# Adjacency kernel on eight cores: units 2 and 3 are dealt to both row blocks in turns, as units 0 and 1 already are

## The chip, the cores and the metric

The kernel runs on the 8 cores of one Trainium2 chip, each with its own 1024 rows of the result. The metric is the device time of the slowest core in microseconds. The cores do not talk to each other.

## The reference, cut to what is computed

`x` is 8192 x 128, `adj` is 8192 x 8192 and sparse with no negative entry in this data, and all arithmetic is float32.

```python
pos = (adj > 0);  neg = (adj < 0)
node = concat([pos @ x, neg @ x], axis=1) @ node_weight + node_bias
edge = (adj @ x) @ edge_weight + edge_bias
out  = layernorm(x + relu(node) + edge)
```

## The kernel before

**Tiles and units.** A core's 1024 rows are two blocks `b` of 512 rows. For each block the 8192 nodes are 64 tiles of 128 nodes: a tile is 128 x 512 float32 of the transposed adjacency (256 KB), node group `k` against the 512 rows of block `b`. Four tiles are a unit (1 MB), and there are 32 units `g`. `work_order` sets their order: (0,0), (1,0), (0,1), (1,1), (0,2), (1,2) and so on up to twelve units, then the rest of block 0 and the rest of block 1. `tiles_of` says which tiles a unit holds. Units 0 and 1 are different from all others: their tiles take turns between the blocks (b 0 and k 0, b 1 and k 0, b 0 and k 1, b 1 and k 1, and so on), so each node group is used twice in a row. Unit 2 holds block 0 with k 4 to 7, and unit 3 block 1 with the same k.

**What a tile costs.** Matmuls are made exact by splitting: ScalarE (ACT) rounds a tile into `adj_hi` (`round_adj`, L378), VectorE (DVE) writes the 0/1 `mask` (`mask_positive`, L441) and the rest `adj_lo` (`split_adj`, L448). `x` is split in the same way into `x_hi` (ACT, `round_x`, L363) and `x_lo` (DVE, `split_x`, L433). TensorE (PE) then runs five matmuls per tile, each 512 columns wide: the mask against x_hi and x_lo into `mask_ps[b]`, adj_hi against x_hi and x_lo and adj_lo against x_hi into `edge_ps[b]`. The four accumulators are four banks.

**Pieces.** `HEAD = [4, 4, 4, 2, 2]` says in how many pieces each of the first five units is loaded and worked on: units 0 to 2 tile by tile, units 3 and 4 two tiles (512 KB) at a time; later units come whole. `X_PIECES` says the same of x: two pieces of one node group (64 KB), three of two groups (128 KB, x pieces 2, 3 and 4), which together are the core's own rows `x_own`, then pieces of four groups through a ring `x_stage`. In units listed in `X_BY_PIECE` each x piece is loaded and split just ahead of the adjacency piece that first needs it (between `mask_positive` and `split_adj` on DVE, before `round_adj` on ACT); for the others, x is split behind the last piece of the unit before. PE works units 0 to 2 with `tile_by_x` (L656 to L664) and the others with `times_mask` and `times_adj` (L599, L600, L610, L611, L615).

**Order.** Each engine has one program written out in order; semaphores count pieces. Loads go out on the queue of SyncE (SP), in program order; the very first adjacency tile goes out on ACT's queue. Nine bfloat16 matmuls on zeros (L646) warm up TensorE before the first tile. At the end the last block is projected, normalised and stored by SP and ACT.

Of the kernel before, what the change touches and what calls it, by code (L numbers as in the profile page):

```python
# [31 lines left out]
P = 128  # L32
COLS = 512
TILES = 4
WIDE = TILES * COLS
RAW_RING = 7
SPLIT_RING = 3
MASK_RING = 2
X_RING = 3
EPS = 1e-5  # L40
NEG_SCALE = -(2.0 ** 64)
MIXED = 6
HEAD = [4, 4, 4, 2, 2]
WARM_UP = 9
X_PIECES = [P, P, 2 * P, 2 * P, 2 * P] + [4 * P] * 14
X_BY_PIECE = (0, 1, 2)


def work_order(blocks, units):
# [19 lines left out]

def tiles_of(g, order):  # L70

    if g < 2:
        return [(t % 2, g * TILES // 2 + t // 2) for t in range(TILES)]
    b, u = order[g]
    return [(b, u * TILES + t) for t in range(TILES)]
# [13 lines left out]
def adj_resnorm(nc, adj, x, params, out):  # L89
    BLOCKS, UNITS = adj.shape[0], adj.shape[1]  # L90
    F = P
    SUBS = COLS // P
    ALL = BLOCKS * UNITS
# [8 lines left out]
    SPLIT_FROM = ALL - SPLIT_RING  # L102


    order = work_order(BLOCKS, UNITS)
    pieces = head_pieces
# [5 lines left out]
    def piece(g, i):  # L112

        return through(g) - len(pieces(g)) + i + 1
# [10 lines left out]
    def x_needed(g, t):  # L125

        return sum(unit < g or unit == g and tile <= t for unit, tile in x_first)

    with ExitStack() as stack:
# [11 lines left out]
        x_hi = sbuf("x_hi", [P, X_TOTAL], F32R)  # L141
        x_lo = sbuf("x_lo", [P, X_TOTAL], F32R)
        raw = sbuf("raw", [P, RAW_RING, WIDE], F32)
        adj_hi = sbuf("adj_hi", [P, SPLIT_RING, WIDE], F32R)
        adj_lo = sbuf("adj_lo", [P, SPLIT_RING, WIDE], F32R)
        mask = sbuf("mask", [P, MASK_RING, WIDE], F32R)
# [20 lines left out]
        mask_ps = [psum(f"mask_ps_{b}", [P, COLS], F32) for b in range(BLOCKS)]  # L167
        edge_ps = [psum(f"edge_ps_{b}", [P, COLS], F32) for b in range(BLOCKS)]
# [13 lines left out]
        raw_loaded = [semaphore(f"raw_loaded_{slot}") for slot in range(RAW_RING)]  # L182
# [6 lines left out]
        x_lo_ready = semaphore("x_lo_ready")  # L189
        negatives_added = semaphore("negatives_added")  # L190
        hi_ready = semaphore("hi_ready")
        lo_ready = semaphore("lo_ready")
        mask_ready = semaphore("mask_ready")
        mask_used = semaphore("mask_used")
        split_used = semaphore("split_used")
# [26 lines left out]
        def cols(t0, t1):  # L222
            return slice(t0 * COLS, t1 * COLS)

        def x_tile(xs, k):
            return xs[:, k * F:(k + 1) * F]
# [23 lines left out]

        def arrivals(g):

            halved = sum(n <= g and n % RAW_RING == g % RAW_RING for n in (ALL, ALL + UNITS))
            return 16 * (g // RAW_RING + (g % RAW_RING >= len(HEAD)) + halved)

        def wait_unit(engine, g, i):
# [5 lines left out]
        def x_due(g, i):  # L262


            if g in X_BY_PIECE:
                t0, t1 = pieces(g)[i]
                return range(x_needed(g, t0 - 1), x_needed(g, t1 - 1))
            if i == len(pieces(g)) - 1 and g + 1 < ALL and g + 1 not in X_BY_PIECE:
                return range(x_needed(g, TILES), x_needed(g + 1, TILES))
# [8 lines left out]
        @block.sync  # L278
        def _(sp):
            def load_x(n):  # L280
                if n < X_HEAD:
                    sp.dma_start(x_raw(n), x_source(n)).then_inc(x_head_loaded[n], 16)  # L282
                    return
                if n - X_HEAD >= X_RING:

                    sp.wait_ge(x_lo_ready, n - X_RING + 1)
                sp.dma_start(x_raw(n), x_source(n)).then_inc(x_loaded[(n - X_HEAD) % X_RING], 16)

            def load_unit(g):
                if g >= RAW_RING:  # L290

                    sp.wait_ge(negatives_added, sum_of(g - RAW_RING) + 1)
                sp.dma_start(raw[:, g % RAW_RING], adj_source(g, 0)).then_inc(raw_loaded[g % RAW_RING], 16)

            def load_in_pieces(g):
                for i, (t0, t1) in enumerate(pieces(g)):
                    if (g, i) == (0, 0):
                        continue
                    if g in X_BY_PIECE:
                        for n in x_due(g, i):  # L300
                            load_x(n)
                    sp.dma_start(raw[:, g, cols(t0, t1)], adj_source(g, i)).then_inc(head_loaded[piece(g, i) - 1], 16)  # L302

            def store(b, s0, s1, nth):
                sp.wait_ge(normed_ready, nth)
                sp.dma_start(out[b, :, s0 * F:s1 * F], normed[:, s0:s1].rearrange("p s f -> p (s f)")).then_inc(stored, 16)

            for n in x_due(0, 0):
                load_x(n)
            for g in range(ALL):  # L310
                if g not in X_BY_PIECE:
                    for n in range(x_needed(g - 1, TILES), x_needed(g, TILES)):
                        load_x(n)
                if g < len(HEAD):
                    load_in_pieces(g)
                else:
                    load_unit(g)
                if g == PARAMS_BEHIND:

                    sp.dma_start(params_sb[:].rearrange("p n f -> p (n f)"), params).then_inc(params_loaded, 16)  # L320
                if g == FIRST_DONE + STORE_AT:
                    store(*rounds[0], 1)
            for n in range(1, len(rounds) - 1):
                store(*rounds[n], n + 1)


            sp.wait_ge(flag_ready, 1)
            with sp.If(sp.value_load(none_negative[0:1, 0:1]) == 0):
                for k in range(ALL):
                    g = ALL + k  # L330

                    sp.wait_ge(mask_used, through(g - MASK_RING))
                    b, u = divmod(k, UNITS)
                    if u == 0:

                        for half in range(2):
                            sp.dma_start(raw[:, g % RAW_RING, cols(2 * half, 2 * half + 2)].rearrange("p (n w) -> p n w", n=2),
                                         adj[half, 0].rearrange("(n b p w) -> b p n w", n=2, b=2, p=P)[b]).then_inc(
                                raw_loaded[g % RAW_RING], 16)
                    else:  # L340
                        n = len(pieces(order.index((b, u))))
                        sp.dma_start(raw[:, g % RAW_RING].rearrange("p (n w) -> p n w", n=n),
                                     adj[b, u].rearrange("(n p w) -> p n w", n=n, p=P)).then_inc(
                            raw_loaded[g % RAW_RING], 16)
                for n, span in enumerate(again):
                    store(*span, len(rounds) + n)
                sp.wait_ge(stored, 16 * (len(rounds) + len(again)))
            sp.wait_ge(stored, 16 * len(rounds))

        @block.gpsimd  # L350
        def _(pool):
            pool.memset(eps_sb[:], EPS).then_inc(constants_set, 1)
            pool.memset(ones[:], 1.0).then_inc(constants_set, 1)
# [6 lines left out]
        def _(act):  # L360
# [4 lines left out]
            def add_up_negatives(n):  # L365
                g0, g1 = SUMS[n]
                slots = raw[:, g0 % RAW_RING:g1 % RAW_RING + 1].rearrange("p g w -> p (g w)")
                act.wait_ge(lo_ready, through(g1))
                act.activation(slots, slots, ACT.Relu, scale=NEG_SCALE,  # L369
                               accum_out=neg_sums[:, n:n + 1]).then_inc(negatives_added, 1)  # L370
# [20 lines left out]
            for g in range(ALL):  # L391
# [6 lines left out]
                for i in range(len(pieces(g))):  # L398
                    if g in X_BY_PIECE:
                        for n in x_due(g, i):  # L400
                            round_x(n)
                    round_adj(g, i)
                    if g not in X_BY_PIECE:
                        for n in x_due(g, i):
# [189 lines left out]
        def _(pe):  # L594
# [68 lines left out]
                pe.wait_ge(lo_ready, piece(g, i))  # L663
                pe.matmul(edge_ps[b][:], x_tile(x_hi, k), lo, start=False, stop=False).then_inc(split_used, 1)  # L664

            for g in X_BY_PIECE:
                for i in range(len(pieces(g))):
                    tile_by_x(g, i)
            for g in range(len(X_BY_PIECE), SPLIT_FROM):
                for i, (t0, t1) in enumerate(pieces(g)):  # L670
                    b, k = tiles_of(g, order)[t0]
                    pe.wait_ge(x_lo_ready, x_needed(g, t1 - 1))
                    pe.wait_ge(mask_ready, piece(g, i))
                    times_mask(mask_ps[b], mask[:, g % MASK_RING], t0, t1, k)
                    pe.wait_ge(hi_ready, piece(g, i))
                    times_adj(edge_ps[b], g, t0, t1, piece(g, i), first=k == 0,
                              last=(b, k + t1 - t0) == (0, UNITS * TILES)).then_inc(split_used, 1)
                if g == FIRST_DONE + PROJECT_AT:
                    pe.wait_ge(params_loaded, 16)
                    project_node(0)  # L680
                    project_edge(1)
# [44 lines left out]
            with nc.body("pe_negatives", valid_engines=[pe.engine]):  # L726
                for k in range(ALL):
                    g = ALL + k
                    b, u = divmod(k, UNITS)
# [59 lines left out]
```

## Time and profile before

| what | value |
|---|---|
| median of 3 runs | 163.69 us (162.99 to 165.43) |
| the profiled execution's own time | 164.92 us |
| its span on the slowest core, core 6 | 163.1 us |
| spans of the eight cores | 160.2 to 163.1 us |
| PE busy in that span | 155.0 us (95%) |
| DVE busy, ACT busy | 133.4 us (82%), 134.4 us (82%) |
| DMA, mean over the span | 237 GB/s |

The time of an execution is longer than the span of its slowest core, here by 1.8 us, since the span runs from the first to the last instruction of a core. A busy PE is a PE with a matmul in flight; matmuls overlap, so the distance from one start to the next says more than their length.

### The profile page before, as it was taken

The numbers are of one execution on the slowest core, as the hardware profiler recorded it, in microseconds if no ns is written. First come the engines' busy times: TensorE is split into PE (matmuls) and PEld (weight loads), VectorE is DVE, ScalarE is ACT, GpSimd is POOL, SyncE is SP. The second block draws the span as 40 slices with busy tenths as digits, with TensorE's granted clock in tenths as the row PEclk, the third lists the DMA queues.
The fourth block names the chain that finished last, engine by engine and source line by source line (L and its number), as shares of the span: only waits on it lengthen the run. The fifth ranks groups of instructions, "written<-read, shape, count | busy, mean of one in ns | idle before, by whom it ended". The sixth has DMA issues, their size and how long they took to land.

```text
span 163.1 us, 1962 instructions; the slowest of 8 cores (160.2 to 163.1 us)
## 1 busy us (share of the span) xinstructions
PE 155.0 (95%) x723; PEld 127.4 (78%) x723; DVE 133.4 (82%) x146; ACT 134.4 (82%) x126; POOL 0.8 (0%) x8
## 2 busy tenths in 40 slices
PE   7879999999999999999999999999999999999960
PEld 2557888888888888888888888888898888889950
DVE  0779999999899999998998887787798985974660
ACT  4558579999999999999999989889889399976310
POOL 1000000000000000000000000000000000000000
PEclk9999999999999999999999999999999999999998
DMA  5899999999998999999899777756996791100001
GB/s 104 236 324 351 331 351 326 343 258 296 357 339 300 346 305 299 353 280 343 283 296 329 277 269 257 257 171 179 239 253 191 221 251 46 64 0 0 2 32 38
DMA packets 9658, 38.74 MB, mean 237 GB/s; under 512 B 1072, under 2 KB 2096, under 8 KB 6192
## 3 DMA queue, kind: packets, MB, share of 16 engines
q1 hardware_dynamic: 9360, 38.28, 74.1%
q10 hardware_dynamic: 288, 0.33, 0.7%
q8 instruction: 6, 0.10, 0.3%
q14 instruction: 4, 0.03, 0.1%
HBM read 38.08 MB, written 0.52 MB: 237 GB/s over the span
## 4 chain that ended last, share of the span: by engine, by line
PE 89%; DMA 4%; SPq 2%; DVE 1%; ACT 0%; issue 0%; DVEq 0%
PE edge_ps L615 16%; PE edge_ps L611 16%; PE edge_ps L610 16%; PE mask_ps L600 16%; PE mask_ps L599 16%; DMA raw<-adj 4%; PE mask_ps L656 1%; PE node_out_ps L621 1%; PE edge_ps L658 1%; PE mask_ps L661 1%; PE edge_ps L664 1%; PE edge_ps L662 1%; PE edge_out_ps L621 1%; SPq L282 1%; SPq L302 1%
## 5 line engine op out<-in xcount | busy, mean ns | idle before, releaser
L448 DVE TENSOR_TENSOR adj_lo<-raw,adj_hi 128x2048 fp32r<-128x2048 f32 (+2 forms) x43 | 74.9, 1741 | 6.7 <-ACT adj_hi L378 6.6
L378 ACT ACTIVATE adj_hi<-raw 128x2048 fp32r<-128x2048 f32 (+2 forms) x43 | 63.4, 1476 | 11.0 <-DMA raw<-adj 7.2
L369 ACT ACTIVATE raw<-raw 128x2048 f32<-128x2048 f32 (+1 forms) x28 | 60.2, 2150 | 2.4 <-DVE adj_lo L448 2.4
L441 DVE TENSOR_SCALAR mask<-raw 128x2048 fp32r<-128x2048 f32 (+2 forms) x43 | 40.8, 950 | 12.7 <-PE mask_ps L600 8.0
L610 PE MATMUL edge_ps<-adj_hi,x_hi 128*128 128x512 f32 (+1 forms) x128 | 46.6, 370 | 0.0
L611 PE MATMUL edge_ps<-adj_hi,x_lo 128*128 128x512 f32 (+1 forms) x128 | 46.5, 369 | 0.0
L599 PE MATMUL mask_ps<-mask,x_hi 128*128 128x512 f32 x116 | 45.2, 390 | 0.0
L600 PE MATMUL mask_ps<-mask,x_lo 128*128 128x512 f32 x116 | 45.1, 389 | 0.0
L615 PE MATMUL edge_ps<-adj_lo,x_hi 128*128 128x512 f32 (+1 forms) x128 | 32.0, 369 | 0.0
L610 PEld LDWEIGHTS edge_ps<-adj_hi,x_hi 128*128 128x128 f32 x128 | 24.1, 188 | 4.1
L611 PEld LDWEIGHTS edge_ps<-adj_hi,x_lo 128*128 128x128 f32 x128 | 24.1, 188 | 4.1
L615 PEld LDWEIGHTS edge_ps<-adj_lo,x_hi 128*128 128x128 f32 x128 | 22.8, 188 | 4.1
L599 PEld LDWEIGHTS mask_ps<-mask,x_hi 128*128 128x128 f32 x116 | 21.8, 188 | 4.5
L600 PEld LDWEIGHTS mask_ps<-mask,x_lo 128*128 128x128 f32 x116 | 21.8, 188 | 4.5
L433 DVE TENSOR_TENSOR x_lo<-x_stage,x_hi 128x512 fp32r<-128x512 f32 x14 | 9.6, 684 | 0.0
L363 ACT ACTIVATE x_hi<-x_stage 128x512 fp32r<-128x512 f32 x14 | 8.6, 614 | 0.0
L385 ACT ACTIVATE std<-mean_var,eps_sb 128x2 f32<-128x2 f32 (+1 forms) x3 | 0.9, 296 | 8.4 <-DVE mean_var L489 8.4
L656 PE MATMUL mask_ps<-mask,x_hi 128*128 128x512 f32 x12 | 5.3, 442 | 1.3 <-DVE mask L441 1.3
L369 ACT ACTIVATION_READ_ACCUMULATOR raw<-raw 128x1 f32 x28 | 5.2, 185 | 0.0
L646 PE MATMUL mask_ps<-normed 128*128 128x512 bf16 x9 | 3.9, 616 | 1.2 <-DVE normed L506 1.2
L656 PEld LDWEIGHTS mask_ps<-mask,x_hi 128*128 128x128 f32 x12 | 2.3, 194 | 3.3 <-issue 2.3
L661 PE MATMUL mask_ps<-mask,x_lo 128*128 128x512 f32 x12 | 4.7, 392 | 0.0
(49 smaller groups left out, 55.3 us busy)
## 6 DMA issues: line engine op xcount, KB each, us to landing
raw<-adj SPq DMA_DIRECT2D x27, 1024.0 KB, 6.9
x_stage<-x SPq DMA_DIRECT2D x14, 256.0 KB, 7.3
raw<-adj SPq DMA_DIRECT2D x11, 256.0 KB, 7.7
raw<-adj SPq DMA_DIRECT2D x4, 512.0 KB, 10.3
x_own<-x SPq DMA_DIRECT2D x3, 128.0 KB, 7.5
params_sb<-params SPq DMA_DIRECT2D x1, 320.0 KB, 7.9
raw<-adj ACTq DMA_DIRECT2D x1, 256.0 KB, 3.3
out<-normed SPq DMA_DIRECT2D x1, 256.0 KB, 2.1
```

The costliest lines, as they stand in the source:

```text
L363: act.activation(x_hi[:, slice(*x_pieces[n])], x_raw(n), ACT.Copy).then_inc(x_hi_ready, 1)
L369: act.activation(slots, slots, ACT.Relu, scale=NEG_SCALE, accum_out=neg_sums[:, n:n + 1]).then_inc(negatives_added, 1)
L378: act.activation(adj_hi[:, g % SPLIT_RING, span], raw[:, g % RAW_RING, span], ACT.Copy).then_inc(hi_ready, 1)
L433: dve.tensor_tensor(x_lo[:, span], x_raw(n), x_hi[:, span].bitcast(F32), ALU.subtract).then_inc(x_lo_ready, 1)
L441: dve.tensor_scalar(mask[:, g % MASK_RING, span], raw[:, g % RAW_RING, span], 0.0, None, ALU.is_gt).then_inc(mask_ready, 1)
L448: dve.tensor_tensor(adj_lo[:, g % SPLIT_RING, span], raw[:, g % RAW_RING, span], adj_hi[:, g % SPLIT_RING, span].bitcast(F32), ALU.subtrac ...
L599: pe.matmul(into[:], x_tile(x_hi, k), mask_unit[:, cols(t, t + 1)], start=k == 0, stop=False)
L600: mm = pe.matmul(into[:], x_tile(x_lo, k), mask_unit[:, cols(t, t + 1)], start=False, stop=k == UNITS * TILES - 1)
L610: pe.matmul(into[:, rows], x_tile(x_hi, k + t), hi, start=first and t == t0, stop=False)
L611: pe.matmul(into[:, rows], x_tile(x_lo, k + t), hi, start=False, stop=False)
L615: mm = pe.matmul(into[:, rows], x_tile(x_hi, k + t), lo, start=False, stop=last and t == t1 - 1)
L656: pe.matmul(mask_ps[b][:], x_tile(x_hi, k), positive, start=k == 0, stop=False)
```

## The change

`TURNS = 4` makes `tiles_of` deal units 2 and 3 in turns too: unit 2 holds both blocks for k 4 and 5, unit 3 both blocks for k 6 and 7. Since node groups 6 and 7 are first used by unit 3 now, x piece 4 moves from the middle of unit 2 to the front of unit 3, on SP, ACT and DVE alike. `X_BY_PIECE` now lists units 0 to 4. PE works units 0 to 2 with `tile_by_x` as before and unit 3 with a new function, `pair_by_turns`, in which the two tiles of a piece go to different blocks. The numbers and sizes of all matmuls, vector operations and transfers stay. The fallback for negative entries, which does not run on this data, reads the new layout.

```diff
+TURNS = 4
-X_BY_PIECE = (0, 1, 2)
+X_BY_PIECE = (0, 1, 2, 3, 4)
...
-    if g < 2:
+    if g < TURNS:
         return [(t % 2, g * TILES // 2 + t // 2) for t in range(TILES)]
...
-            for g in X_BY_PIECE:
+            for g in range(TURNS - 1):
                 for i in range(len(pieces(g))):
                     tile_by_x(g, i)
-            for g in range(len(X_BY_PIECE), SPLIT_FROM):
+            def pair_by_turns(g, i):
+
+                t0, t1 = pieces(g)[i]
+                k = tiles_of(g, order)[t0][1]
+                pe.wait_ge(x_lo_ready, x_needed(g, t1 - 1))
+                pe.wait_ge(mask_ready, piece(g, i))
+                for b, t in enumerate(range(t0, t1)):
+                    positive = mask[:, g % MASK_RING, cols(t, t + 1)]
+                    pe.matmul(mask_ps[b][:], x_tile(x_hi, k), positive, start=False, stop=False)
+                    mm = pe.matmul(mask_ps[b][:], x_tile(x_lo, k), positive, start=False, stop=False)
+                mm.then_inc(mask_used, 1)
+                pe.wait_ge(hi_ready, piece(g, i))
+                for b, t in enumerate(range(t0, t1)):
+                    hi = adj_hi[:, g % SPLIT_RING, cols(t, t + 1)]
+                    pe.matmul(edge_ps[b][:], x_tile(x_hi, k), hi, start=False, stop=False)
+                    pe.matmul(edge_ps[b][:], x_tile(x_lo, k), hi, start=False, stop=False)
+                pe.wait_ge(lo_ready, piece(g, i))
+                for b, t in enumerate(range(t0, t1)):
+                    mm = pe.matmul(edge_ps[b][:], x_tile(x_hi, k), adj_lo[:, g % SPLIT_RING, cols(t, t + 1)],
+                                   start=False, stop=False)
+                mm.then_inc(split_used, 1)
+
+            for g in range(TURNS - 1, TURNS):
+                for i in range(len(pieces(g))):
+                    pair_by_turns(g, i)
+            for g in range(TURNS, SPLIT_FROM):
```

On DVE the program from the third tile of unit 2 (head_loaded_10) to the second piece of unit 4 (head_loaded_15) was this; a 512-wide row is one tile, a 1024-wide row a piece of two.

```order
26 L441 TENSOR_SCALAR mask<-raw 128x512 [waits mask_used,head_loaded_10]
27 L433 TENSOR_TENSOR x_lo<-x_own,x_hi 128x256 [waits x_hi_ready,x_head_loaded_4]
28 L448 TENSOR_TENSOR adj_lo<-raw,adj_hi 128x512 [waits hi_ready]
29 L441 TENSOR_SCALAR mask<-raw 128x512 [waits mask_used,head_loaded_11]
30 L448 TENSOR_TENSOR adj_lo<-raw,adj_hi 128x512 [waits hi_ready]
31 L441 TENSOR_SCALAR mask<-raw 128x1024 [waits mask_used,head_loaded_12]
32 L448 TENSOR_TENSOR adj_lo<-raw,adj_hi 128x1024 [waits hi_ready]
33 L441 TENSOR_SCALAR mask<-raw 128x1024 [waits mask_used,head_loaded_13]
34 L448 TENSOR_TENSOR adj_lo<-raw,adj_hi 128x1024 [waits hi_ready]
35 L433 TENSOR_TENSOR x_lo<-x_stage,x_hi 128x512 [waits x_hi_ready,x_loaded_0]
36 L441 TENSOR_SCALAR mask<-raw 128x1024 [waits mask_used,head_loaded_14]
37 L448 TENSOR_TENSOR adj_lo<-raw,adj_hi 128x1024 [waits hi_ready]
```

In the changed program the same stretch of DVE is this (line numbers are 2 higher).

```order
26 L443 TENSOR_SCALAR mask<-raw 128x512 [waits mask_used,head_loaded_10]
27 L450 TENSOR_TENSOR adj_lo<-raw,adj_hi 128x512 [waits hi_ready]
28 L443 TENSOR_SCALAR mask<-raw 128x512 [waits mask_used,head_loaded_11]
29 L450 TENSOR_TENSOR adj_lo<-raw,adj_hi 128x512 [waits hi_ready]
30 L443 TENSOR_SCALAR mask<-raw 128x1024 [waits mask_used,head_loaded_12]
31 L435 TENSOR_TENSOR x_lo<-x_own,x_hi 128x256 [waits x_hi_ready,x_head_loaded_4]
32 L450 TENSOR_TENSOR adj_lo<-raw,adj_hi 128x1024 [waits hi_ready]
33 L443 TENSOR_SCALAR mask<-raw 128x1024 [waits mask_used,head_loaded_13]
34 L450 TENSOR_TENSOR adj_lo<-raw,adj_hi 128x1024 [waits hi_ready]
35 L443 TENSOR_SCALAR mask<-raw 128x1024 [waits mask_used,head_loaded_14]
36 L435 TENSOR_TENSOR x_lo<-x_stage,x_hi 128x512 [waits x_hi_ready,x_loaded_0]
37 L450 TENSOR_TENSOR adj_lo<-raw,adj_hi 128x1024 [waits hi_ready]
```

The split of x piece 4 went behind the first mask of unit 3, and the split of x piece 5 behind the first mask of unit 4; nothing was added.

On PE the first piece of unit 3 and its waits were this before.

```order
63 L599 MATMUL mask_ps_1<-mask,x_hi 128x512 [waits mask_ready,x_lo_ready]
64 L600 MATMUL mask_ps_1<-mask,x_lo 128x512
65 L599 MATMUL mask_ps_1<-mask,x_hi 128x512
66 L600 MATMUL mask_ps_1<-mask,x_lo 128x512
67 L610 MATMUL edge_ps_1<-adj_hi,x_hi 128x512 [waits hi_ready]
```

And now this.

```order
63 L679 MATMUL mask_ps_0<-mask,x_hi 128x512 [waits mask_ready,x_lo_ready]
64 L680 MATMUL mask_ps_0<-mask,x_lo 128x512
65 L679 MATMUL mask_ps_1<-mask,x_hi 128x512
66 L680 MATMUL mask_ps_1<-mask,x_lo 128x512
67 L685 MATMUL edge_ps_0<-adj_hi,x_hi 128x512 [waits hi_ready]
```

The matmuls stand at the same places and wait for the same counters; the first two now go to block 0's bank, and x_lo_ready has to stand at the count of x piece 4, which was reached in unit 2 before.

SyncE issued the loads of the head in this order before, from x piece 2 on.

```order
5 L282 DMA x_own<-x 128x256
6 L302 DMA raw<-adj 128x512 x4
7 L282 DMA x_own<-x 128x256
8 L302 DMA raw<-adj 128x512 x2
9 L282 DMA x_own<-x 128x256
10 L302 DMA raw<-adj 128x512 x2
11 L302 DMA raw<-adj 128x1024 x2
```

And it issues them in this order now.

```order
5 L283 DMA x_own<-x 128x256
6 L303 DMA raw<-adj 128x512 x4
7 L283 DMA x_own<-x 128x256
8 L303 DMA raw<-adj 128x512 x4
9 L283 DMA x_own<-x 128x256
10 L303 DMA raw<-adj 128x1024 x2
```

The load of x piece 4 went behind the last two tiles of unit 2; everything up to the second tile of unit 2 stands where it stood.

## Rows read from the trace of the kernel before

**Rows 1.** The page: busy time, and the span in 40 slices.

```profile
PE 155.0 (95%) x723; PEld 127.4 (78%) x723; DVE 133.4 (82%) x146; ACT 134.4 (82%) x126; POOL 0.8 (0%) x8
...
PE   7879999999999999999999999999999999999960
```

**Rows 2.** Stretches of core 6: length, busy us (x instructions) by engine, PEclk, DMA share, GB/s.

```profile
5.00:10.00 5.00, 4.59 (x19) 3.11 (x18) 3.90 (x8) 2.51 (x5) 0.00 (x0) 1.00 1.00 285
10.00:15.00 5.00, 4.15 (x18) 2.98 (x18) 4.05 (x9) 3.68 (x7) 0.00 (x0) 1.00 1.03 335
15.00:20.00 5.00, 5.00 (x24) 4.14 (x23) 5.00 (x12) 3.13 (x5) 0.00 (x0) 1.00 1.01 341
...
25.00:150.00 125.00, 125.00 (x578) 104.46 (x577) 108.88 (x89) 115.42 (x97) 0.00 (x0) 1.00 0.79 251
```

**Rows 3.** Waits of PE on core 6: us in total, times, longest.

```profile
PE mask_ps L656 <- DVE mask L441: 1.3, 2, 0.8
```

**Rows 4.** Timeline of PE and DVE on core 6, tiles 4 to 6.

```profile
10.95 0.43 DVE L441 TENSOR_SCALAR mask<-raw 128x512 fp32r<-128x512 f32 x1 [1.01 <-DMA raw<-adj]
...
11.52 0.47 PE L656 MATMUL mask_ps<-mask,x_hi 128*128 128x512 f32 x1 [0.85 <-DVE mask L441]
...
12.76 0.44 PE L656 MATMUL mask_ps<-mask,x_hi 128*128 128x512 f32 x1
...
13.97 0.40 PE L656 MATMUL mask_ps<-mask,x_hi 128*128 128x512 f32 x1
```

**Rows 5.** Timeline of PE on core 6: the last tile of unit 2, then unit 3.

```profile
19.66 0.39 PE L656 MATMUL mask_ps<-mask,x_hi 128*128 128x512 f32 x1
...
20.79 0.39 PE L599 MATMUL mask_ps<-mask,x_hi 128*128 128x512 f32 x1
21.02 0.39 PE L600 MATMUL mask_ps<-mask,x_lo 128*128 128x512 f32 x1
```

**Rows 6.** Timeline of core 6's queue of SyncE: start us, us, issue.

```profile
3.62 2.09 SPq L302 DMA_DIRECT2D raw<-adj  x4
5.75 0.44 SPq L282 DMA_DIRECT2D x_own<-x  x1
6.23 1.35 SPq L302 DMA_DIRECT2D raw<-adj  x2
7.62 0.71 SPq L282 DMA_DIRECT2D x_own<-x  x1
8.37 2.67 SPq L302 DMA_DIRECT2D raw<-adj  x4
```

**Rows 7.** Timeline of DVE and ACT on core 6: x piece 4, then unit 3.

```profile
17.59 0.42 DVE L433 TENSOR_TENSOR x_lo<-x_own,x_hi 128x256 fp32r<-128x256 f32 x1
17.92 0.68 DVE L448 TENSOR_TENSOR adj_lo<-raw,adj_hi 128x512 fp32r<-128x512 f32 x1
...
18.75 1.06 ACT L378 ACTIVATE adj_hi<-raw 128x1024 fp32r<-128x1024 f32 x1 [1.31 <-DMA raw<-adj]
...
19.46 0.68 DVE L441 TENSOR_SCALAR mask<-raw 128x1024 fp32r<-128x1024 f32 x1
20.07 1.22 DVE L448 TENSOR_TENSOR adj_lo<-raw,adj_hi 128x1024 fp32r<-128x1024 f32 x1
```

**Rows 8.** Timeline of core 4: DVE and PE at the start of unit 3.

```profile
18.49 0.69 DVE L441 TENSOR_SCALAR mask<-raw 128x1024 fp32r<-128x1024 f32 x1 [0.26 <-DMA raw<-adj]
...
19.45 0.39 PE L599 MATMUL mask_ps<-mask,x_hi 128*128 128x512 f32 x1
```

**Rows 9.** Timeline of core 5: DVE and ACT at the start of unit 4.

```profile
23.07 0.69 DVE L433 TENSOR_TENSOR x_lo<-x_stage,x_hi 128x512 fp32r<-128x512 f32 x1
23.79 1.06 ACT L378 ACTIVATE adj_hi<-raw 128x1024 fp32r<-128x1024 f32 x1 [1.37 <-DMA raw<-adj]
23.79 0.69 DVE L441 TENSOR_SCALAR mask<-raw 128x1024 fp32r<-128x1024 f32 x1
```

**Rows 10.** Timeline of core 6: the warm-up matmuls.

```profile
1.19 3.89 PE L646 MATMUL mask_ps<-normed 128*128 128x512 bf16 x9 [1.19 <-DVE normed L506]
```

**Rows 11.** Spans and granted clocks of three cores.

```profile
core 4: 160.2 us, clock 0.999
core 5: 161.3 us, clock 0.994
core 6: 163.1 us, clock 0.996
```

**Rows 12.** Waits of SyncE's queue for the last stores, core 5, then core 6.

```profile
SPq L129 <- DMA out<-normed: 0.8, 1, 0.8
...
SPq L129 <- DMA out<-normed: 2.2, 1, 2.2
```

More of the change, by code:

```diff
@@ L251, in arrivals @@
         def arrivals(g):
-            halved = sum(n <= g and n % RAW_RING == g % RAW_RING for n in (ALL, ALL + UNITS))
+            halved = sum(n <= g and n % RAW_RING == g % RAW_RING for n in (ALL, ALL + 1, ALL + UNITS, ALL + UNITS + 1))
             return 16 * (g // RAW_RING + (g % RAW_RING >= len(HEAD)) + halved)
@@ L333, in _ @@
                     b, u = divmod(k, UNITS)
-                    if u == 0:
+                    if u < TURNS // 2:
                         for half in range(2):
+                            by_tile = HEAD[2 * u + half] == TILES
                             sp.dma_start(raw[:, g % RAW_RING, cols(2 * half, 2 * half + 2)].rearrange("p (n w) -> p n w", n=2),
-                                         adj[half, 0].rearrange("(n b p w) -> b p n w", n=2, b=2, p=P)[b]).then_inc(
-                                raw_loaded[g % RAW_RING], 16)
+                                         adj[half, u].rearrange("(n b p w) -> b p n w" if by_tile else "(n p b w) -> b p n w",
+                                                                n=2, b=2, p=P)[b]).then_inc(raw_loaded[g % RAW_RING], 16)
                     else:
```

## The prediction

> **What bounds the kernel now.** I read the busy shares first: PE is busy for 155.0 of 163.1 us and full in every slice from the fifth to the one before the end [rows 1]. The stretches of the slowest core put a border to that: up to 15 us PE is busy for 4.59 and 4.15 of 5 us, and from 15 us on for all of it; from 25 to 150 us it is busy for 125.00 of 125 [rows 2]. Busy hides short waits, since a matmul lasts 0.39 us and the next starts after 0.23 [rows 5], so I looked at starts. The last tile of unit 2 starts at 19.66 and unit 3 at 20.79: 1.13 us for five matmuls, 0.226 each, the pace at which PE runs when nothing holds it. The tiles before that show when this pace begins. Tile 4 (the first of unit 1) comes late: DVE has waited 1.01 us for its data, and PE 0.85 us behind it. From there the starts are 1.24, then 1.21 us apart [rows 4], and then 1.13. So PE waits for anything only in the first 13 us, where all that the list of waits puts down to missing data is 1.3 us in two waits [rows 3]. Behind 13 us the end is set by the number of matmuls, and that is the row to hold against the change: the first tile that the change touches is the third of unit 2, which PE starts two tiles before 20.79, at about 18.5 us.
>
> **The change part by part.**
>
> *Matmuls.* Same number, same width, same count per piece. Unit 2 keeps its order of five per tile, with another bank every second tile. In unit 3 four matmuls in a row into one bank become two and two. Starts inside `tile_by_x`, which changes the bank with each matmul, and starts in `times_mask`, which stays on one bank, are both 0.23 us apart: 1.13 us for five from 19.66, and 20.79 to 21.02 [rows 5]. So the banks cost 0.
>
> *What a rule would say.* Units 0 and 1 already walk over all four banks, and the granted clock in their stretches is 1.00, the 2.4 GHz level [rows 2]. The Trainium skill (TensorE: Matmul & The Clock Gate, section "A second HAM failure mode: psum-queue depth-cycling") says that cycling through PSUM banks in each iteration can make PE idle briefly between groups, so that its clock swings between full and half; it speaks against this change, and by this trace units 0 and 1 do not show it. By the rule the sum would grow by the price of the third rival below; by the row by 0, which I take.
>
> *Transfers.* The load of x piece 4 (128 KB) goes behind two tiles (512 KB). SP has issued the four tiles of unit 1 from 3.62, x piece 3 at 5.75 and two tiles of unit 2 at 6.23; only then comes the issue that moves, at 7.62 [rows 6]. Everything that PE waits for before 13 us was issued ahead of it and stays so. At 341 GB/s [rows 2] the last two tiles of unit 2 land 0.131 MB / 341 GB/s = 0.38 us earlier and x piece 4 lands 0.524 / 341 = 1.54 us later. The first piece of unit 3 has the same bytes ahead of it as before, so it lands when it did, at about 18.75 on core 6, where ACT starts on it after waiting [rows 7]. PE has no use for the tiles that come earlier: 0 gained.
>
> *DVE and ACT, unit 3.* The split of x piece 4 took a step of 0.33 us (17.59 to 17.92) in unit 2 and is now between the first mask of unit 3 and its adj_lo [rows 7]. On core 6 that mask starts 0.33 earlier, at 19.13, which is behind the landing at 18.75. Its step is 0.61 (19.46 to 20.07), so the split runs from 19.74 for 0.42 to 20.16. The hand-over from DVE to PE takes 0.14 (a mask that ends at 11.38 lets PE start at 11.52 [rows 4]): 20.30. PE is free at 20.79, so 0.49 us of slack is left where 0.51 was (19.46 + 0.68 + 0.14 = 20.28). adj_lo of that piece starts at 19.74 + 0.33 = 20.07, as before. On ACT the rounding of x piece 4 moves into the 1.31 us that it spent waiting for unit 3's data [rows 7]. Cost on core 6: 0.
>
> *The leading core.* The cover is thinner where PE is further ahead. On core 4 DVE waits for the data of unit 3 until 18.49, so the mask cannot start earlier, and the split comes on top: 18.49 + 0.61 + 0.42 + 0.14 = 19.66, while PE is ready at 19.45 [rows 8]. That is a new wait of 0.21 us on a core that ends 2.9 us ahead of the slowest [rows 11]: it costs nothing in the metric.
>
> *x piece 5.* Its split moves behind the first mask of unit 4. PE needs both in either order, so this changes something only where DVE used the wait for data to do the split. Core 5 is such a case: split at 23.07, mask at 23.79, when ACT too has the data that it waited 1.37 for [rows 9]. Now the split ends at 23.79 + 0.60 + 0.69 = 25.08, with the hand-over 25.22. PE reaches unit 4 on core 5 near 25.2 (4.53 us for twenty matmuls behind the start of unit 3, which is 4 x 1.13). Cost 0 to 0.1 us there, and 0 on core 6. Other queues are not touched; SP issues x piece 5 at the same place.
>
> *Sum.* 0 for matmuls, 0 for transfers, 0 for the splits on the slowest core; bounds 0.4 gained and 0.2 lost. Against the profiled execution that is 164.92 + 0. That execution is 1.2 us above the median of the three runs, so I forecast the median itself: 163.7 us.
>
> **The rivals.**
>
> *Faster, the head starts sooner.* Part of the 1.3 us that PE waits for data early on could go, if x piece 4 shared the DMA engines with tiles issued before it. For it: the engines are full, DMA share 1.00 in that stretch [rows 2]. Against it: the issue at 7.62 is followed at once by 128x512 tiles that would share in the same way, so one load in flight takes another's place. Its price is the 0.38 us of 128 KB, 163.3 us; its far bound is all 1.3 us [rows 3], 162.4 us.
>
> *Slower, PE waits for x_lo at the front of unit 3.* This is core 4's wait on the slowest core. It decides when the first piece of unit 3 lands more than 0.87 us later than on core 6 here (20.79 - 0.14 - 0.42 - 0.61 = 19.62, against 18.75 [rows 5, 7]), and then costs one for one what is over that; before the change the limit was 20.79 - 0.14 - 0.68 = 19.97, so the change alone can cost at most 0.35 us. Time 164.0 us. For it speaks that landings differ from core to core; against it, that a core with late landings also has a late PE, as core 6 has.
>
> *Slower, the clock falls over the changed banks.* Units 2 and 3 are 40 matmuls. The nine warm-up matmuls of the same width take 3.89 us [rows 10], 0.43 each, against 0.226: 40 x 0.2 = 8 us more, 171.7 us. The rows of units 0 and 1 speak against it.
>
> *It does not do what it says.* Taking turns halves the x that a tile needs, which matters only where PE waits for x. It already had turns where PE waits and gets them where PE does not. That has the time of the forecast, and is in truth its reason.
>
> **How the numbers follow.** Forecast with no change 0.83, faster by a head start 0.07, the small wait in unit 3 0.06, the clock 0.02, something I don't see 0.02. A difference under 2% (3.3 us) is about what cannot be told from no change in this kernel. Only the clock case and the unseen one leave it, and the head start has no room to (1.3 us are 0.8%): faster 0.02, within 0.95, slower 0.03. The bounds of my costs are narrower than the scatter of the kernel itself: three runs lie from 162.99 to 165.43, and the trace shows two sources of it that the change leaves alone: the early waits for data, and the last stores, which SP waited for 2.2 us on core 6 and 0.8 us on core 5 [rows 12]. So the range goes from 162.4, the far bound of the head start, to 165.3, just short of the highest run.
>
> **What would show it.** In the trace after, starts of PE should be 1.13 us apart per tile from 13 us to the end, with `pair_by_turns` at 0.227 per matmul. Tiles 10 and 11 should be rounded by ACT some 0.4 us earlier against PE's place, with longer waits of ACT for data behind them or none. DVE should do the x_own split between a 1024-wide mask and its adj_lo and end before PE gets there, except on the core that leads, where up to 0.2 us may show. The wait of PE for tile 4's data should still be there. I would be wrong if the waits before 13 us shrank on most cores, if PE idled at unit 3 on the slowest core, or if the granted clock left 1.00 between 15 and 25 us.

## The result, and the profile after

| | kernel before | changed kernel |
|---|---|---|
| median, lowest to highest | 163.95 us (162.99 to 165.43, 6 runs) | 165.69 us (164.88 to 166.67, 6 runs) |
| ratio, 95% interval | | 1.0131 (1.0096 to 1.0166) |
| the profiled execution | 164.92 us | 165.65 us |
| spans of the eight cores in it | 160.2 to 163.1 us | 162.3 to 163.8 us |

The ratios here and below compare fast executions alone: those in which one half of the chip ran longer at a lower clock, or which took over 1.5% more than the fastest of their kernel, are left out. The change costs 1.3%, with an interval that lies wholly above 1, and the forecast was no change. In the profiled execution every core is now about as late as the one late core of before; in each of the other five, one to three cores still end by 161.5 us. The profile after says first that the loss did not happen where the change was made. Stretches of its slowest core, core 0, in the columns of [rows 2]:

```profile
5.00:10.00 5.00, 3.95 (x17) 2.77 (x17) 3.70 (x8) 2.42 (x5) 0.00 (x0) 1.00 0.90 266
10.00:15.00 5.00, 5.00 (x23) 3.91 (x22) 4.93 (x13) 3.82 (x7) 0.00 (x0) 1.00 1.01 329
15.00:20.00 5.00, 5.00 (x23) 4.02 (x22) 4.54 (x11) 3.15 (x5) 0.00 (x0) 1.00 0.99 329
25.00:150.00 125.00, 124.84 (x575) 103.80 (x574) 108.98 (x89) 115.23 (x98) 0.00 (x0) 1.00 0.76 251
```

In these stretches PE is full from 10 us on but for 0.16 us, and the granted clock stays at 1.00. PE's last matmuls confirm it. First before on core 6, then after on core 0, each the slowest of its profile:

```profile
156.79 0.71 PE L640 MATMUL mask_ps<-params_sb,rest_support 128*128 128x128 f32 x4
```

```profile
156.75 0.71 PE L642 MATMUL mask_ps<-params_sb,rest_support 128*128 128x128 f32 x4
```

Over all cores these last matmuls start at 155.5 to 156.9 us before and at 155.7 to 156.8 after: the same. All of the loss lies behind them: from the start of the last matmul to the end of the span a core takes 4.2 to 4.4 us before (core 6: 5.9) and 6.1 to 7.0 us after. The waits of SyncE's queue for the end show it. Core 1 before, where things went well, and core 1 after (us in total, times, longest):

```profile
SPq L129 <- DMA out<-normed: 1.1, 1, 1.1
SPq L129 <- PEq L129: 0.2, 1, 0.2
```

```profile
SPq L130 <- DMA out<-normed: 3.0, 1, 3.0
SPq L130 <- PEq L130: 0.5, 1, 0.5
```

The wait for the last stores grew by 1.9 us, and the wait for PE at the final barrier by 0.3. On all eight cores the first is 2.6 to 3.3 us after; before it was 0.8 to 1.1 on seven cores and 2.2 on core 6 [rows 12]. The transfers from 157 us on tell which store. Core 1 before, then after; the row of a queue has packets, MB and share, the row of an issue KB and us to landing:

```profile
out<-normed ACTq DMA_DIRECT2D x1, 64.0 KB, 1.8
```

```profile
out<-normed ACTq DMA_DIRECT2D x1, 64.0 KB, 3.7
```

And the queue q8, kind "instruction", has a packet in other places. On core 1 before one packet lies between 150 and 157 us, and one between 159 and 162:

```profile
q8 instruction: 1, 0.02, 0.9%
...
q8 instruction: 1, 0.02, 3.6%
```

After, the first of these stretches has none; there is one between 159 and 162, and another behind 162:

```profile
q8 instruction: 1, 0.02, 3.2%
...
q8 instruction: 1, 0.02, 1.9%
```

These packets are 16 KB each (6 of them are 0.10 MB on the page of before), and they move when PE's program alone is edited, as the experiments show: they are PE's own program. One comes about every 26 us while PE works. Each core has two behind 150 us. I call the first of the two the core's fetch. Before, it starts near 153.5 us on six cores, at 157.7 on core 0 and at 160.3 on core 6. After, it starts at 159.5 to 160.3 on all eight, which is when ACT has issued the last store (158.9 on core 1).

The second one matters less than it looks. On the seven good cores of before it starts at 159.4 to 161.0 us, about when the store's last packets move or later; on core 1 it starts at 160.1, lasts 1.7 us, and the span is over at 161.0. After, it starts at 163.0 to 164.1, on every core behind the end of the span. So what the late cores have in common is that the first of the two comes late. Over the twelve profiles of this document with the branch hint, explained below (all but e10 and e12), the first starts at 159.2 us or later on 33 cores, and their spans are 162.2 us and more; on the other 63 it starts by 158.4, and their spans are 162.0 us and less.

That PE fetches its program in 16 KB blocks is what the Trainium skill says (Runtime: NRT & Kernel Launch, section "Instruction fetch mechanics"); it calls the cost of such a boundary mostly hidden. By this trace that is so between 25 and 150 us, where core 6 before has five such packets and PE is busy for all of it [rows 2].

Why did the fetch move? The matmuls are as many (x723 on both pages), but the pages count one instruction less after. Before, then after:

```profile
span 163.1 us, 1962 instructions; the slowest of 8 cores (160.2 to 163.1 us)
```

```profile
span 163.8 us, 1961 instructions; the slowest of 8 cores (162.3 to 163.8 us)
```

The missing one is an entry of PE's program that only waits. Where a PE instruction has two counters to wait for, one of the waits stands ahead of it as an entry of its own. Unit 2 before needed x piece 4 in its third tile, and so had one such entry (`mask_ready` with `x_hi_ready`) that the changed program does not have. All of PE's program behind it moved by that one place.

### The profile page after: what moved, and what is told of

Read it like the earlier page. It is cut to its first block, busy times and chain, and to the rows that moved or that the text cites. A ratio compares the mean times of both kernels' runs of the same rounds, so it can differ in the third digit from the quotient of the medians.

```text
span 163.8 us, 1961 instructions; the slowest of 8 cores (162.3 to 163.8 us)
## 1 busy us (share of the span) xinstructions
PE 155.1 (95%) x723; PEld 127.1 (78%) x723; DVE 133.6 (82%) x146; ACT 134.0 (82%) x126; POOL 0.8 (0%) x8
## 4 chain that ended last, share of the span: by engine, by line
PE 78%; DMA 9%; SPq 7%; DVE 1%; issue 1%; ACT 0%; DVEq 0%
PE mask_ps L601 15%; PE edge_ps L617 15%; PE edge_ps L612 15%; PE edge_ps L613 15%; PE mask_ps L602 15%; DMA raw<-adj 9%; SPq L303 5%; SPq L283 1%; PE node_out_ps L623 1%; PE edge_out_ps L623 1%; DVE mask L443 1%; SPq L288 0%; DVE stats L562 0%; ACT normed L418 0%; PE mask_ps L637 0%
## 5 line engine op out<-in xcount | busy, mean ns | idle before, releaser
L612 PE MATMUL edge_ps<-adj_hi,x_hi 128*128 128x512 f32 (+1 forms) x124 | 45.1, 370 | 0.0
L613 PE MATMUL edge_ps<-adj_hi,x_lo 128*128 128x512 f32 (+1 forms) x124 | 44.9, 368 | 0.0
L601 PE MATMUL mask_ps<-mask,x_hi 128*128 128x512 f32 x112 | 43.8, 392 | 0.2 <-DVE mask L443 0.2
L602 PE MATMUL mask_ps<-mask,x_lo 128*128 128x512 f32 x112 | 43.6, 389 | 0.0
L617 PE MATMUL edge_ps<-adj_lo,x_hi 128*128 128x512 f32 (+1 forms) x124 | 30.7, 368 | 0.0
L613 PEld LDWEIGHTS edge_ps<-adj_hi,x_lo 128*128 128x128 f32 x124 | 23.3, 188 | 4.0
L612 PEld LDWEIGHTS edge_ps<-adj_hi,x_hi 128*128 128x128 f32 x124 | 23.3, 188 | 4.0
L601 PEld LDWEIGHTS mask_ps<-mask,x_hi 128*128 128x128 f32 x112 | 21.0, 188 | 5.1 <-issue 0.9
L658 PE MATMUL mask_ps<-mask,x_hi 128*128 128x512 f32 x12 | 5.0, 416 | 1.0 <-DVE mask L443 1.0
L664 PE MATMUL edge_ps<-adj_hi,x_lo 128*128 128x512 f32 x12 | 4.7, 393 | 0.0
L666 PE MATMUL edge_ps<-adj_lo,x_hi 128*128 128x512 f32 x12 | 4.7, 392 | 0.0
```

Source lines behind the costliest of these rows:

```text
L601: pe.matmul(into[:], x_tile(x_hi, k), mask_unit[:, cols(t, t + 1)], start=k == 0, stop=False)
L602: mm = pe.matmul(into[:], x_tile(x_lo, k), mask_unit[:, cols(t, t + 1)], start=False, stop=k == UNITS * TILES - 1)
L612: pe.matmul(into[:, rows], x_tile(x_hi, k + t), hi, start=first and t == t0, stop=False)
L613: pe.matmul(into[:, rows], x_tile(x_lo, k + t), hi, start=False, stop=False)
L617: mm = pe.matmul(into[:, rows], x_tile(x_hi, k + t), lo, start=False, stop=last and t == t1 - 1)
```

## The experiments

All times are against the kernel before, run on the same chip.

| run | median us | ratio | 95% interval |
|---|---|---|---|
| changed kernel | 165.69 | 1.0131 | 1.0096 to 1.0166 |
| e1_wait_back | 163.81 | 1.0009 | 0.9968 to 1.0049 |
| e2_before_one_less | 165.31 | 1.009 | 1.0055 to 1.0125 |
| e3_wait_behind_hint | 163.52 | 0.9988 | 0.9952 to 1.0025 |
| e4_branch_at_once | 163.42 | 0.9974 | 0.9938 to 1.001 |
| e5_before_branch_at_once | 163.42 | 0.9966 | 0.9934 to 0.9998 |
| e6_ten_more | 163.56 | 0.997 | 0.9935 to 1.0005 |
| e7_one_less_still | 165.57 | 1.0101 | 1.0065 to 1.0137 |
| e8_branch_behind_store | 167.63 | 1.0254 | 1.0173 to 1.0334 |
| e9_after_no_last_store | 165.21 | 1.0095 | 1.0057 to 1.0132 |
| e10_before_no_last_store | 163.49 | 0.9991 | 0.9957 to 1.0025 |
| e11_ten_more_branch_at_once | 163.61 | 0.9988 | 0.9964 to 1.0011 |
| e12_before_no_hint | 165.99 | 1.0139 | 1.0082 to 1.0195 |

**One entry.** The changed kernel with the entry back:

```diff
-                if x_due(g, i):
+                if x_due(g, i) or (g, i) == (2, 2):
                     pe.wait_ge(x_hi_ready, x_needed(g, t))
```

> The changed kernel with one entry put back into PE's program: ahead of the third tile of unit 2 PE waits again for x_hi of x piece 3, which has long been there. Theory A (place of an instruction fetch): the change left PE's program one entry shorter, by which a 16 KB fetch of PE's instructions falls on the last store instead of some 6 us ahead of it; with the entry back the store from ACT's queue lands in under 2 us on most cores, spans are 160 to 161.5 us and the ratio to the kernel before is 1.000 (0.996 to 1.004). Theory B (the new order of units 2 and 3 itself costs, on PE or in what follows from it): nothing changes for it, the store takes 3 to 4 us as in the changed kernel, ratio 1.010 to 1.017.

Measured: 1.0009, with 1962 instructions again. The spans are 160.3 to 161.3 us. Core 1:

```profile
q8 instruction: 1, 0.02, 1.0%
...
out<-normed ACTq DMA_DIRECT2D x1, 64.0 KB, 1.7
...
SPq L130 <- DMA out<-normed: 0.9, 1, 0.9
```

The packet is back between 150 and 157 us on seven cores (core 0 has it at 158.2), and the store is fast. This kernel has the new order of units in full, so that order costs nothing that can be told from zero: the interval allows 0.5% at most.

The other way round, the kernel before without that entry:

```diff
-                if x_due(g, i):
+                edge_first = (g, i) == (2, 2)
+                if edge_first:
+                    pe.wait_ge(hi_ready, piece(g, i))
+                    pe.matmul(edge_ps[b][:], x_tile(x_hi, k), hi, start=False, stop=False)
+                elif x_due(g, i):
                     pe.wait_ge(x_hi_ready, x_needed(g, t))
...
-                pe.wait_ge(hi_ready, piece(g, i))
-                pe.matmul(edge_ps[b][:], x_tile(x_hi, k), hi, start=k == 0, stop=False)
+                if not edge_first:
+                    pe.wait_ge(hi_ready, piece(g, i))
+                    pe.matmul(edge_ps[b][:], x_tile(x_hi, k), hi, start=k == 0, stop=False)
```

> The kernel before, untouched in its order of units, with one entry less in PE's program: at the third tile of unit 2 PE runs the edge matmul with x_hi ahead of the mask matmul with x_hi, so that the separate wait for x_hi is not needed. Theory A: a fetch of PE's instructions falls on the last store on all cores, which lands 3 to 4 us after its issue; ratio 1.009 to 1.016. Theory B: ratio 1.000 (0.997 to 1.003).

Measured: 1.009, with 1961 instructions. Seven of eight cores fetch at 159.2 to 160.4 us and span 162.2 to 163.3; the eighth, core 2, fetches at 157.9 and spans 161.0. On core 1:

```profile
out<-normed ACTq DMA_DIRECT2D x1, 64.0 KB, 3.3
```

Theory A holds in both directions, and theory B falls. (This edit also swaps the first two matmuls of one tile; e1_wait_back, which goes the other way, swaps none.)

**Where the entry stands.** The entry put back into the changed kernel behind the hint (a mark with which PE's program announces its final branch):

```diff
+            pe.wait_ge(mask_ready, through(ALL - 1))
             first_half(ALL - 1, last=True).then_inc(half_done, 1)
```

> The changed kernel with the entry put back behind the branch hint (a second wait for the last mask ahead of the first half of the last unit) instead of in unit 2. If the place of PE's last entries decides when the fetch is made, this is as good as the kernel before: ratio 1.000, store under 2 us. If the place of the branch hint decides, or the order of units does, it stays as in the changed kernel: 1.010 to 1.016.

Measured: 0.9988. The fetch is at 153.3 to 155.3 us on five cores and at 157.9 to 158.3 on three, ahead of the store on all eight. The hint itself stands where it does in the changed kernel, so its place does not decide alone; the place of what comes behind does. The changed kernel with ten entries more, and with one less:

```diff
+                    if 12 <= g < 22:
+                        pe.wait_ge(mask_ready, piece(g, i))
                     pe.wait_ge(hi_ready, piece(g, i))
```

> The changed kernel with ten redundant waits in PE's program (for a mask that has been waited for already, in units 12 to 21), so that its tail stands ten entries further on. Theory A, with a boundary that PE's sequencer passes: the sixth fetch is made near 153 us or before on all eight cores and not on seven of them, the last store takes under 2 us everywhere, ratio 0.993 to 1.001 against the kernel before. If only the exact place of before is good, it is 1.010 to 1.016.

```diff
-                if x_due(g, i):
+                edge_first = (g, i) == (2, 0)
+                if edge_first:
...
+                elif x_due(g, i):
```

> The changed kernel with one entry less still in PE's program (the edge matmul first at the first tile of unit 2). Theory A: the boundary lies further behind the last wait, the fetch stays at about 160 us on all cores, ratio 1.010 to 1.017 as in the changed kernel. If the time swings with each entry (odd and even, say), it is 1.000.

Measured: 0.997 with ten more, and the fetch at 152.8 to 154.1 us on all eight cores. With one less 1.0101, but not quite as expected: two cores of eight (3 and 5) fetched at 154.8 and 153.2 us and spanned 161.0 and 160.4, the six others at 159.4 and later and spanned 162.5 to 163.9. So it is an edge on which timing still has a say, not a fixed address, and the kernel before sat near it too: of its 30 runs that count beside e1 to e4, 12 had a core with a span of 162.1 us or more, with a median of 164.6 us against 163.3 for the other 18.

**What releases the late fetch.** PE branches to its end behind a wait for ACT's last rows. Without it:

```diff
-            pe.wait_ge(last_rows_ready, 1)
             pe.br_ne(none, 0, on_true="pe_done", on_false="pe_negatives").branch_hint(far)
             with nc.body("pe_negatives", valid_engines=[pe.engine]):
+                pe.wait_ge(last_rows_ready, 1)
```

> The changed kernel without PE's wait for the last rows ahead of its final branch; the wait stands in the branch's other arm instead, which does not run. Theory A with the fetch released by that wait: PE branches near 157.5 us, the fetch is over before the store is issued at 159, and the ratio is 1.000 or below (0.993 to 1.003). If the fetch comes from passing a place in the program long before, or if the order of units costs, it stays at 1.010 to 1.016.

Measured: 0.9974, with the changed kernel's 1961 instructions. The fetch moved to 157.4 to 158.4 us on seven cores and 153.5 on one, ahead of the store. On core 1 the packet lies between 157 and 159 us:

```profile
q8 instruction: 1, 0.02, 4.0%
...
out<-normed ACTq DMA_DIRECT2D x1, 64.0 KB, 1.8
```

The same edit on the kernel before:

> The kernel before with PE's wait for the last rows moved behind its final branch, into the arm that does not run. Its own profile had one core of eight with the fetch of PE's instructions on the last store (160.3 us, the store took 3.0 us). Theory A: that core was a near miss of the same kind, and a run is as long as its slowest core, so with the branch at once no core has it: spans of all cores 160 to 161.5 us, ratio 0.993 to 1.000. If the late store of that core had another cause, one core in eight shows it again and the ratio is 1.000.

Measured: 0.9966 (0.9934 to 0.9998), the only version whose interval lies below the kernel before, if barely. The fetch is ahead of the store on all eight cores here too. One of its 12 runs had a core at 162.1 us or more. Both remedies at once, ten entries and no wait:

> The changed kernel with both remedies: ten redundant waits in PE's program and the branch without a wait. Each alone gave 0.997. If both only take away the cores on which the fetch comes late, they don't add up: 0.994 to 1.000. If the branch at once also brings PE's end forward, it is below that.

Measured: 0.9988. They don't add up.

**Does the fetch slow the store, or PE?** PE waits for all stores ahead of its branch:

```diff
-            pe.wait_ge(last_rows_ready, 1)
+            pe.wait_ge(stored, 16 * len(rounds))
```

> The changed kernel with PE waiting for all four stores, not for the last rows, ahead of its final branch. If the fetch slows the store by sharing a DMA engine with it, the store from ACT's queue lands in 1.8 us and not 3.7; PE's branch and its fetch then come behind it. If the end then still waits for the fetch, the span is 162.5 to 164 us and the ratio 1.008 to 1.02; if nobody waits for the fetch, it is 161 to 161.5 us and 1.000. If the store's delay has another cause, it stays at 3 to 4 us and the two add up: ratio 1.02 and above.

Measured: 1.0254. On core 1 the store is fast again, and everybody waits for PE instead:

```profile
out<-normed ACTq DMA_DIRECT2D x1, 64.0 KB, 1.6
...
SPq L130 <- PEq L130: 4.0, 1, 4.0
SPq L130 <- DMA out<-normed: 0.8, 1, 0.8
```

The fetch went with the branch: it starts at 161.0 to 162.0 us on seven cores, as it went the other way in e4. So the fetch does slow the store when both are in flight, and the final barrier waits 3.6 to 4.0 us for a PE that branches without its instructions. The eighth, core 5, fetched at 157.8 us, and there the wait for PE is 0.6. By the ratio alone this would be the expectation's last case (1.02 and above, another cause for the slow store), which the store's 1.6 us excludes; it is above the 1.008 to 1.02 that I gave for this outcome, since I had not counted that the branch starts a whole store later.

The changed kernel's own profile shows the store held up. On its core 1 the fetch's packet lies from 159.9 to 161.5 us. Of the 144 packets of the store's queue 135 start between 159 and 160.2 us, none between 160.2 and 161.45, and 9 between 161.45 and 162:

```profile
q10 hardware_dynamic: 135, 0.06, 17.9%
...
q10 hardware_dynamic: 9, 0.00, 6.5%
```

To part the two costs, the changed kernel without the store from ACT's queue:

```diff
-            sp.wait_ge(stored, 16 * len(rounds))
+            sp.wait_ge(stored, 16 * (len(rounds) - 1))
...
-            act.wait_ge(last_rows_ready, 1)
-            act.dma_start(out[b, :, s0 * F:s1 * F], normed[:, s0:s1].rearrange("p s f -> p (s f)")).then_inc(stored, 16)
```

> The changed kernel without the 64 KB store from ACT's queue: the last 128 rows' quarter of block 1 is not written, the rest is. This parts the two ways in which the late fetch can lengthen the end. If it does so by slowing that store alone, spans fall to 160 to 161 us and the ratio to the kernel before is 0.990 to 1.000. If PE itself comes late to the end because its branch waits for its instructions, spans stay at 162 to 163.3 us and the ratio is 1.006 to 1.014 without any store to slow.

> The kernel before without the same store (the same quarter is not written): what the store alone costs there, for comparison. It ends 1.6 to 1.8 us behind its issue, and the next store, from SP's queue, ends some 0.3 us ahead of it, so spans fall by 0.2 to 0.4 us and the ratio is 0.995 to 0.999 in either case.

Measured: 1.0095 without a store to slow, and 0.9991 for the kernel before without it; the 0.1 to 0.5% that I expected the second to gain can't be told from nothing. In the first, core 3 fetched at 161.3 us and core 1 at 153.8; their waits at the end, core 3 first:

```profile
SPq L130 <- PEq L130: 2.6, 1, 2.6
SPq L130 <- DMA out<-normed: 0.6, 1, 0.6
```

```profile
SPq L130 <- DMA out<-normed: 0.6, 1, 0.6
SPq L130 <- PEq L130: 0.2, 1, 0.2
```

PE alone keeps the end as late as in the changed kernel (core 3 spans 164.0 us, core 1 160.8). The slow store ran beside that and was nearly as long; taking it away gives little back (1.0131 or, by its interval, 1.0096 and more with it). The longest wait in the list was for the store, but the one that ended last was for PE: the 0.5 us behind it, against 0.2 where all is well.

**What the hint does.** The kernel before with a redundant wait in place of the hint, so that no other entry moves:

```diff
-            far = pe.mark_branch_hint_location()
+            pe.wait_ge(mask_ready, through(ALL - 3))
...
-            pe.br_ne(none, 0, on_true="pe_done", on_false="pe_negatives").branch_hint(far)
+            pe.br_ne(none, 0, on_true="pe_done", on_false="pe_negatives")
```

> The kernel before without the branch hint; a redundant wait stands in its place, so every other entry of PE's program keeps its place. If the early fetch near 153 us is the sequencer's own, made when it passes a boundary, nothing changes: 0.997 to 1.003, fetch near 153 on most cores. If it is the hint that makes it fetch the branch's target early, all cores fetch at about 160 us and the ratio is 1.009 to 1.017.

Measured: 1.0139. But neither branch of the expectation had it whole: all cores still fetch at 153.1 to 154.4 us, and again at 159.4 to 160.7 and 162.6 to 163.9, one fetch more than in any kernel with the hint. So at this length of the program a fetch near 153 is made without the hint too, and it does not help. I read this so: the hint turns that fetch into the right one, and in the changed kernel the early fetch did not come about and PE went for its instructions only on branching. The rows count packets and don't say what is in them, so this reading is not shown. The Trainium skill (the same page and section) says that a taken branch to a target outside the pages at hand stalls until the target's page has been fetched. The wait of 4.0 us in e8_branch_behind_store agrees.

## Why the prediction was wrong

- **The head, PE and the new order** held. With the entry back the ratio is 1.0009. Banks and clock: granted 1.00, and the twenty matmuls of unit 3 take 4.53 us on six cores, as before (4.61 on core 0, 4.55 on core 1), so rival 3 did not occur. One of my signs of being wrong did show: PE's listed waits before 13 us shrank on five of eight cores. That is scatter of one execution: PE starts unit 3 at 20.14 us on the mean of the cores in four profiles of the old order, and at 20.12 in nine of the new one.
- **The splits** held in mechanism. On core 0 after, the first mask of unit 3 waits for its data, and the x split comes between it and adj_lo, as shown here with PE's start of unit 3:

```profile
18.84 0.69 DVE L443 TENSOR_SCALAR mask<-raw 128x1024 fp32r<-128x1024 f32 x1 [0.40 <-DMA raw<-adj]
...
19.45 0.42 DVE L435 TENSOR_TENSOR x_lo<-x_own,x_hi 128x256 fp32r<-128x256 f32 x1
...
20.03 0.41 PE L679 MATMUL mask_ps<-mask,x_hi 128*128 128x512 f32 x1
```

  The split ends at 19.87. With my 0.14 for the hand-over PE could start at 20.01, and it started at 20.03: of the slack that I gave the slowest core as 0.49 us, 0.02 were left. The 0.49 were core 6's figure in one execution, and the hand-over was taken from another pair, mask to PE. In e7_one_less_still, on core 0, PE did wait and started 0.05 behind the split's end, by which 0.11 would be left:

```profile
19.14 0.42 DVE L435 TENSOR_TENSOR x_lo<-x_own,x_hi 128x256 fp32r<-128x256 f32 x1
...
19.61 0.50 PE L684 MATMUL mask_ps<-mask,x_hi 128*128 128x512 f32 x1
```

  In the profile after no core shows a wait over 0.03 us at that place. But in the eight experiments that keep the new order 13 of 64 cores do, 0.07 to 0.58 us (late data included), so rival 2 does occur, now on one core and now on another. The ratios of e1 (1.0009) and e6 (0.997) show no cost of it.
- **The transfers** held: tiles 10 and 11 came earlier and gained nothing. ACT rounds tile 10 on the mean of the cores 2.24 us ahead of PE's start on it, 1.57 before; I had said some 0.4 us.
- **The step that failed** is "*Matmuls.* Same number, same width, same count per piece", from which I took that PE's program is otherwise as it was. I counted matmuls and not entries, and my sum has no term for what comes behind the last matmul. One wait entry was gone; a trace shows it only in the page's count of instructions, 1961 for 1962. Without it PE's fetch came at 159.5 us and later instead of some 6 us earlier, and both the last store and PE's final branch waited for it. The price at the end was some 2.2 us a core, and 1.7 us in the medians.
- **The sign was in my rows.** I read SP's wait of 2.2 us for the last stores on core 6 [rows 12] as scatter "that the change leaves alone". It was the same event, a late fetch on that core (160.3 us), in the kernel before. What sets core 6 apart is between 150 and 157 us: core 5 has a q8 packet there (at 154.0) and core 6 has none. With that row I would have had a rival with a price: all cores like core 6.
- **The range** ended at 165.3, and 165.69 lies outside. A price for the late fetch on all cores, core 6's 164.92 and above, would have moved its end.

What stays open: why a single entry tips the hinted fetch, and why cores with the same program differ. There is also a third moment: without the edit of e4, eight cores of these profiles fetch 1.1 to 1.8 us behind the start of the last matmul, before the last rows are ready, and their spans are 160.8 to 161.3 us. The experiments show that both the hint and the place of the last entries are needed, and how it ends; the rule by which the sequencer picks its moment they don't show.

## What to carry to other kernels

When a change moves nothing on the engine that bounds and the time still moves by a per cent, compare what lies between the last matmul and the end of the span, then the instruction fetches from some 10 us ahead of the end, before looking for a cause in the edit. Count a program's wait entries as well as its work: any of them shifts all that follows. A branch near the end should be taken, or its target fetched, while others still work, and a program that ends on such an edge is worth a few redundant entries.

## What the runs showed of the hardware

- A taken branch of PE without its instructions held the final barrier for 3.6 to 4.0 us on seven cores (e8_branch_behind_store). The fetch itself took 0.9 to 1.4 us of it; the second one, some 3 us behind the first, starts when the span is over.
- A 16 KB fetch in flight beside a 64 KB store lengthened it from 1.8 to 3.7 us (core 1), though it is one packet on another queue: 9 of the 144 packets of the store's queue moved only when the fetch's packet was through.
- The branch hint was worth 1.4% of this kernel where it worked (e12_before_no_hint), and whether it worked depended on one program entry (e1_wait_back 1.0009, e2_before_one_less 1.009).
